# A Flamingo layer on one core: the maximum tiles run 16 instead of 26 tiles ahead of their group

## The chip, the cores and the metric

The kernel runs on one core of a Trainium2 chip. The metric is the device time of one execution in microseconds (us), taken as the median of several runs.

## What is computed

The reference is a gated cross-attention layer, followed by a mixture of experts, for four sequences of 512 tokens and width 256. Cut to what matters here:

```python
def attention(x, cross_input):                    # 16 heads of 16
    att = einsum('bhqd,bhkd->bhqk', q, k) * scale
    att = where(causal, att, -inf)
    y = einsum('bhqk,bhkd->bhqd', softmax(att), v)
    attc = einsum('bhqd,bhkd->bhqk', qc, kc) * scale
    y = y + einsum('bhqk,bhkd->bhqd', softmax(attc), vc)
    return y @ Wp + bp

x = x + tanh(g_xattn[0]) * attention(layernorm(x), ctx_512)
x = x + tanh(g_ffn[0]) * experts_top2(layernorm(x))   # router, 8 experts, gelu
```

The softmax over self scores is causal, the one over cross scores is over all 512 keys. Both subtract the row maximum before the exponential.

## The kernel before, in words

The program has three parts. First come the layer norm, the transposes and the projections of the four batches. Then comes attention. Last are the experts, with the routed tokens in 39 slots.

**Attention.** It goes batch by batch (b = 0 to 3), in each batch over four groups of four heads (g = 0 to 3), and in each group over eight units. Units 0 to 3 are the self half: key tile kt against the queries from kt on, so they are 512, 384, 256 and 128 columns wide. Units 4 to 7 are the cross half, all 512 wide. This text writes (b, g) for a group and u for a unit. A unit has, on TensorE, the scores of two pairs of heads (L1679), to each of which a second matmul adds the negated row maximum (L1682, out of `maxrow`), and the values of the unit before it (L1636). ScalarE takes the exponential of each pair (L883, two per unit) and GpSimd zeroes the triangle of a self unit (L742).

**Maximum tiles.** The row maxima need the scores a first time. `max_tiles` (L157) lists 26 tiles for a group: four `below31` (TensorE L1532, then VectorE L1027 and L1028), two `below2` (L1532, then L1030), four `diagonal` (L1545 and four times L1532, then L1034) and 16 `cross` (L1537, then L1024). In the texts they are called B, b, D and c. At the first c of a group a small operation, L1022, joins the maxima of the blocks below the diagonal. When all 26 are reduced, TensorE turns the maxima (`turn_max`, four transposes, L1588) and VectorE copies them into `maxrow` (L1038). TensorE starts a group only once its `maxrow` is there (L1665).

**The ring.** These tiles and the other small pieces go through three banks in a ring. TensorE writes a tile only when VectorE has read the tile three places in front of it (L1581). The other pieces are `turn_self` and `turn_cross` (transposes of an output, L1593; VectorE L1043 to L1052), `turn_y`, `turn_x2`, `project`, `route` and `rank`, of which groups 0, 1 and 2 of every batch but the first have their share. The pieces `turn_max`, `project` and `route` carry a number q: the tiles between the last one that they need and themselves. TensorE waits ahead of the piece until VectorE has read that last one (L1586). A q of 1 makes TensorE catch VectorE up almost entirely, a large q costs no wait.

**What sets the order.** The order is written out by hand in tables. `FIRST`, `SHARED` and `FINAL` say how many maximum tiles each of the eight units of a group takes, for batch 0, batches 1 and 2, and batch 3. `turn_unit` says in which unit the turn for the next group stands. `step_tiles` (L172) fills the units from one stream of maximum tiles, group after group. TensorE and VectorE both follow it, each in order, so a wait of one holds everything behind it. In a unit the tiles are cut in three pieces (L1672): one after the first pair of scores, one or two after the second, the rest after the values.

**Elsewhere.** ScalarE converts a tile of expert weights in unit 5 (L899), and GpSimd then subtracts it from the fp32 tile (L769). SyncE loads the q and k of a group for the next batch one group after the slot is free (`load_group`, L508).

Of the kernel before, what the change touches and what calls it, by code (L numbers as in the profile page):

```python
# [19 lines left out]
def flamingo_layer(nc, x, ctx_512, g_xattn, g_ffn, Wk, bk, Wq, bq, Wv, bv, Wck, bck, Wcq, bcq,  # L20
# [15 lines left out]
    G = H // 4  # L36
# [59 lines left out]
    with ExitStack() as whole:  # L96
# [54 lines left out]
        NM = 26  # L151
        PER_STEP = NM + 3
# [10 lines left out]
        assert len(max_tiles(0)) == NM  # L165


        FIRST = [[3, 5, 4, 4, 4, 5, 5, 4]] + 3 * [[4, 4, 3, 3, 4, 5, 5, 4]]
        SHARED = [[4, 4, 2, 1, 2, 2, 3, 3], [4, 4, 3, 2, 1, 4, 4, 4], [4, 4, 2, 2, 3, 5, 4, 4], [4, 4, 3, 2, 3, 5, 4, 4]]
        FINAL = [[1, 1, 1, 1, 1, 2, 2, 2], [3, 3, 3, 3, 3, 1, 1, 0], [4, 4, 4, 4, 4, 4, 0, 0], 8 * [0]]  # L170

        def step_tiles(g, first, last):  # L172

            table = FIRST if first else FINAL if last else SHARED
            stream = [tile for ahead in range(1 if first else 2, 4 if last else 6) for tile in max_tiles(ahead % G)]
            turn_unit = ([6, 5, 3, 3] if first else [1, 5, 6, 3] if last else [1, 3, 3, 3])[g]
            at = sum(sum(row) for row in table[:g])
            units = []  # L180
            for u in range(8):
                tiles = stream[at:at + table[g][u]]
                at += table[g][u]
                if u == turn_unit and not (last and g == G - 1):
                    tiles.insert(0 if u == 1 else 2, ("turn_max", g + 1, None))
                if u == 2 and not (g == 0 and first):
                    tiles.insert(0, ("turn_cross", g - 1, 0))
                if g == 0 and not first:
                    tiles[2:2] = {3: [("turn_y", 0, None), ("turn_y", 1, None)], 4: [("project", 0, None)]}.get(u, [])
                    if u == 5:  # L190
                        tiles.insert(1, ("project", 1, None))
                if g == 1 and not first:
# [30 lines left out]
        first_tiles = max_tiles(0) + [("turn_max", 0, 0)]  # L223
        EARLY = [0] + (NPT - 1) * [1] + TT * [4]
        EARLY.append(AHEAD - sum(EARLY))
        FIRST_BATCH = AHEAD + NM + G * PER_STEP - 1
        PER_BATCH = G * PER_STEP + FINISH + 1

        def ring_index(b, n):

            ring = AHEAD + n if b == 0 else b * PER_BATCH + (FIRST_BATCH - PER_BATCH + n)
            return ring, RING_BANK + ring % RING

        def turned(b, g, half, last):
# [12 lines left out]
            step = [one for tiles in step_tiles(G - 1, False, False) for one in tiles]
            return ring_index(b, step.index(tile) + 1 - len(step))[0]
# [1554 lines left out]
```

How the kernel before makes its waits and increments, by code:

```python
        def wait(eng, s, value):  # L100
            if not (isinstance(value, int) and value <= 0):
                eng.wait_ge(s, value)
# [389 lines left out]
            def store(sp, b):  # L493
                for n in range(NPT):
                    sp.wait_ge(s_pjlo, b * NPT + n + 1)
                    w, j = n // KT // 2, n % KT
                    if n // KT % 2 == 0:
                        sp.dma_start(q_dram[b, :, :, :, :, w, j].rearrange("g h d l n -> (g h d) l n"),
                                     pj_out[:, b % 2 * NPT + n]).then_inc(s_projout[b], 16)
                    else:
                        for again in range(2):
                            sp.dma_start(k_dram[b, :, :, :, again, :, w, j].rearrange("g h d l n -> (g h d) l n"),
                                         pj_out[:, b % 2 * NPT + n]).then_inc(s_projout[b], 16)
# [1 line left out]
            @block.sync  # L506
# [27 lines left out]
                def load_x(b):  # L534
                    sp.wait_ge(s_xn, b)
                    sp.dma_start(x_in[:], x_rows[b].rearrange("t p c -> p t c")).then_inc(s_x, 16)
# [1 line left out]
                def projections(b):  # L539
                    sp.wait_ge(s_tr, b * 3 + 3)
                    sp.dma_start(ctx_in[:], ctx_rows[b + 1].rearrange("t p c -> p t c")).then_inc(s_ctx, 16)
                    store(sp, b)
# [15 lines left out]
                projections(1)  # L559
                load_x(3)
                sp.wait_ge(s_projout[0], 16 * NST)
                for g in range(2):
# [111 lines left out]
            @block.gpsimd  # L674
# [47 lines left out]
                pool.wait_ge(s_tbp, 16 * 9 + 1)
```

## Time and profile before

| | |
|---|---|
| median of 3 runs | 623.89 us (623.29 to 623.95) |
| the profiled execution, its own time | 623.06 us |
| its span in the trace | 621.2 us |
| TensorE busy | 555.3 us (89%) |
| VectorE busy | 505.7 us (81%) |
| ScalarE busy | 368.9 us (59%) |
| attention, first to last exponential | 93.7 to 472.8 us |

The profile shows one execution. The span is the time between the first and the last instruction in the trace, and 1.9 us of the execution's own time lie outside it. Busy shares are averages over the three parts, so they say little about attention alone. There, the start of the first exponential of a group (L883) marks the group's start, and from one such start to the next is a group's time.

### The profile page before, as it was taken

To read this page: it belongs to the slowest core of one execution; us is meant where nothing else is said; L and a number is where in the kernel's file an instruction comes from. 1 tells how busy PE (TensorE), PEld (TensorE's weight loads), DVE (VectorE), ACT (ScalarE), POOL (GpSimd) and SP (SyncE) were. 2 spreads that over 40 slices of the span, in tenths; PEclk is the share of its full clock that TensorE was granted. 3 is DMA by queue.
4 is the path that set the end of the run, shared out by engine and by line. 5 is a ranking of instruction groups with operands and counts; after the bars stand their busy time and mean duration, and the time that the engine had idled before them with its cause. 6 is when DMAs were issued, how large, how long until landed. Compare 5 with 4: busy or idle time off the path is not lost.

```text
span 621.2 us, 13857 instructions
## 1 busy us (share of the span) xinstructions
PE 555.3 (89%) x5236; PEld 291.2 (47%) x5236; DVE 505.7 (81%) x1159; ACT 368.9 (59%) x540; POOL 212.3 (34%) x281
## 2 busy tenths in 40 slices
PE   3999978899999899999899999999888978999980
PEld 2555333333233343343433333433324977899980
DVE  4676798899998899989898998787834798777877
ACT  4545515655665566567557657567578654566651
POOL 5200002133123232752241652252661366733330
PEclk9999999999999999999999999999999998999996
DMA  7879898199963142143131231131024223332376
GB/s 161 277 237 363 301 263 205 44 279 285 255 202 103 35 136 88 50 137 100 39 137 35 93 130 55 66 103 35 26 69 144 87 63 101 105 97 87 102 256 220
DMA packets 71761, 86.47 MB, mean 139 GB/s; under 512 B 8368, under 2 KB 63280, under 8 KB 71696
## 3 DMA queue, kind: packets, MB, share of 16 engines
q1 hardware_dynamic: 68288, 76.27, 41.0%
q0 software_dynamic: 3408, 9.33, 4.4%
q8 instruction: 42, 0.69, 0.5%
q14 instruction: 23, 0.19, 0.1%
HBM read 43.03 MB, written 42.55 MB: 138 GB/s over the span
## 4 chain that ended last, share of the span: by engine, by line
PE 57%; DVE 26%; issue 5%; POOL 5%; ACT 4%; DMA 2%; DVEq 0%; SPq 0%; POOLq 0%; ACTq 0%
PE bank L1636 11%; DVE negmax L1024 10%; PE bank L1722 6%; PE bank L1732 5%; PE bank L1532 5%; PE bank L1537 4%; PE bank L1679 4%; PE bank L1511 4%; PE bank L1682 4%; PE bank L1545 3%; PE bank L1518 2%; PE bank L1593 2%; POOL xs_dram L785 2%; ACT probs_mem L883 2%; PE bank L1557 2%
## 5 line engine op out<-in xcount | busy, mean ns | idle before, releaser
L883 ACT ACTIVATE probs_mem<-bank 128x1024 f32<-128x1024 f32 (+3 forms) x256 | 211.5, 864 | 141.6 <-PE bank L1682 140.3
L1024 DVE TENSOR_REDUCE negmax<-bank 128x1 f32<-128x512 f32 x256 | 159.5, 681 | 4.1 <-PE bank L1537 3.4
L1636 PE MATMUL bank<-probs_mem,v_all 128*32 128x512 f32 (+3 forms) x1024 | 115.9, 524 | 3.7 <-POOL probs_mem L742 2.5
L1679 PE MATMUL bank<-qk 64*128 64x512 f16 (+3 forms) x512 | 116.8, 343 | 1.3 <-ACT probs_mem L883 1.0
L1682 PE MATMUL bank<-maxrow,pick 64*128 64x512 f16 (+3 forms) x512 | 114.8, 338 | 0.0
L1537 PE MATMUL bank<-qk 64*128 64x512 f16 x256 | 86.9, 383 | 11.7 <-DVE negmax L1024 9.5
L741 POOL TENSOR_TENSOR pool_tick<-half_neg 128x1 f32<-128x1 f32 x64 | 12.5, 195 | 183.4 <-ACT probs_mem L883 182.7
L796 POOL DMA_INDIRECT ys_dram<-v_all,target x39 | 44.9, 1152 | 67.4 <-DVE target L1349 43.5
L1732 PE MATMUL bank<-qk,v_all 128*128 128x256 f16 x468 | 58.8, 276 | 9.0 <-DVE v_all L1354 9.0
L1537 PEld LDWEIGHTS bank<-qk 64*128 64x128 f16 x256 | 22.5, 93 | 84.0 <-DVE negmax L1024 59.1
L1722 PE MATMUL bank<-v_all,qk 128*128 128x128 f16 x936 | 58.9, 219 | 1.3 <-ACT v_all L910 1.3
L1532 PE MATMUL bank<-qk 64*128 64x128 f16 (+2 forms) x448 | 57.4, 243 | 1.5 <-DVE negmax L1024 0.4
L1722 PEld LDWEIGHTS bank<-v_all,qk 128*128 128x128 f16 x936 | 54.2, 98 | 1.6 <-ACT v_all L910 1.6
L1340 DVE COPY qk<-arena 128x4096 f16 x39 | 51.9, 1333 | 2.6 <-issue 1.5
L1034 DVE TENSOR_REDUCE negmax<-bank 128x4 f32<-128x512 f32 x64 | 42.9, 686 | 12.6 <-PE bank L1532 10.2
L769 POOL TENSOR_TENSOR arena<-w_early,arena 128x1024 f16<-128x1024 f32 x16 | 34.1, 2133 | 54.4 <-ACT arena L899 54.3
L1732 PEld LDWEIGHTS bank<-qk,v_all 128*128 128x128 f16 x468 | 44.3, 99 | 15.4 <-DVE v_all L1354 10.5
L1532 PEld LDWEIGHTS bank<-qk 64*128 64x128 f16 x448 | 26.6, 94 | 43.6 <-issue 23.1
L1679 PEld LDWEIGHTS bank<-qk 64*128 64x128 f16 x512 | 33.8, 94 | 26.5 <-issue 10.5
L1682 PEld LDWEIGHTS bank<-maxrow,pick 64*128 64x128 f16 x512 | 38.6, 95 | 12.4 <-issue 0.3
L1511 PE MATMUL bank<-arena,probs_mem 128*128 128x512 f16 x168 | 39.7, 388 | 3.7 <-ACT v_all L847 3.7
L742 POOL TENSOR_SCALAR_AFFINE_SELECT probs_mem<-probs_mem 128x512 f32<-128x512 f32 x64 | 40.7, 636 | 0.0
(217 smaller groups left out, 796.4 us busy)
## 6 DMA issues: line engine op xcount, KB each, us to landing
xs_dram<-xn SPq DMA_DIRECT2D x16, 1028.0 KB, 16.3
k_dram<-arena SPq DMA_DIRECT2D x32, 256.0 KB, 3.1
qk<-q_dram SPq DMA_DIRECT2D x16, 512.0 KB, 4.3
qk<-k_dram SPq DMA_DIRECT2D x16, 512.0 KB, 5.0
w_early<-in_L_ffn_w_dram SPq DMA_DIRECT2D x16, 512.0 KB, 3.8
v_all<-xs_dram SPq DMA_DIRECT2D x39, 128.5 KB
q_dram<-arena SPq DMA_DIRECT2D x16, 256.0 KB, 3.1
probs_mem<-ys_dram SPq DMA_DIRECT2D x6, 512.0 KB, 7.0
```

The source lines that it names most:

```text
L796: pool.indirect_dma_start(ys_dram[:, :], bass.IndirectOffsetOnAxis(ap=target[:, s:s + 1], axis=0), y_sb[:, s % RB, :], None).then_inc(s_ys ...
L883: act.activation(probs[:, u % 4, 2 * pair:2 * pair + 2, 0:n], bank[:, 2 * pair:2 * pair + 2, 0:n], ACT.Exp).then_inc(s_exp, 1)
L1024: ins = dve.tensor_reduce(negmax[:, par, q, c:c + 1], bk_, X, ALU.max, negate=True)
L1340: dve.tensor_copy(w_slot[:, s % RB].rearrange("p a l n -> p (a l n)"), we[:, bass.ds(e, 1)].rearrange("p e a l n -> p (e a l n)")).then_in ...
L1511: last = pe.matmul(bank[:, 3 + n % 4, :], w[:, at + k, m], a[:, k if nk > 1 else KT, :], start=(i == 0), stop=(i == len(passes) - 1))
L1532: return pe.matmul(bk_[:, to:to + keys.stop - keys.start], q_st[rows_of(j), slot, 0, j // 2, q * P:(q + 1) * P], k_st[rows_of(j), slot, 0, ...
L1537: return pe.matmul(bk_, q_st[rows_of(a), slot, 1, a // 2, q * P:(q + 1) * P], k_st[rows_of(a), slot, 1, a // 2, :], start=True, stop=True)
L1636: last = pe.matmul(bank[32 * j:32 * j + 32, SUM_BANK, q0:T], v_all[:, b if g >= 0 else b - 1, half, kt, h:h + 32], probs[:, kt, j, 0:T - q ...
L1679: pe.matmul(bank[:, j, 0:T - q0], k_st[rows_of(j), g, half, piece, kt * P:(kt + 1) * P], q_st[rows_of(j), g, half, piece, q0:T], start=Tru ...
L1682: last = pe.matmul(bank[:, j, 0:T - q0], pick[rows_of(j), 2 * half + j // 2, :], maxrow[rows_of(j), g % 2, q0:T], start=False, stop=True)
L1722: last = pe.matmul(bank[:, 2 + s % 2, m * P:(m + 1) * P], w_slot[:, s % RB, 0, w, at:at + P], xt[:, s % 2, 2 * a + k, :], start=(k == 0 an ...
L1732: last = pe.matmul(bank[:, 4 + s % 2, 0:C], h[:, s % 2, m, :], w_slot[:, s % RB, 1, w, m * C:(m + 1) * C], start=(m == 0 and h is h_hi and ...
```

## The change

The stream of maximum tiles for later groups runs 16 tiles further than the group's own batch needs, where it was 26. Batch 0 takes 120 maximum tiles where it took 130, batches 1 and 2 take 104 as before with the same numbers per unit, and batch 3 takes 62 where it took 52. The turns stand later, in units 7, 6, 5 and 5 of batch 0, in units 3, 6, 6 and 5 of batches 1 and 2, and in units 5, 6 and 6 of batch 3. The numbers in `SHARED` are the same, but the tiles that they take are other ones: each group now starts with c tiles of the next group, where it started in the middle of the stream.

```diff
-        FIRST = [[3, 5, 4, 4, 4, 5, 5, 4]] + 3 * [[4, 4, 3, 3, 4, 5, 5, 4]]
+
+        LEAD = 16
+        FIRST = [[3, 4, 4, 4, 4, 4, 4, 4]] + 2 * [[4, 4, 3, 3, 4, 4, 4, 4]] + [[4, 4, 3, 3, 4, 4, 4, 3]]
         SHARED = [[4, 4, 2, 1, 2, 2, 3, 3], [4, 4, 3, 2, 1, 4, 4, 4], [4, 4, 2, 2, 3, 5, 4, 4], [4, 4, 3, 2, 3, 5, 4, 4]]
-        FINAL = [[1, 1, 1, 1, 1, 2, 2, 2], [3, 3, 3, 3, 3, 1, 1, 0], [4, 4, 4, 4, 4, 4, 0, 0], 8 * [0]]
+        FINAL = [[2, 2, 2, 2, 2, 2, 1, 1], [4, 4, 3, 3, 3, 3, 2, 2], [4, 4, 4, 4, 4, 3, 1, 0], 8 * [0]]
...
-            stream = [tile for ahead in range(1 if first else 2, 4 if last else 6) for tile in max_tiles(ahead % G)]
-            turn_unit = ([6, 5, 3, 3] if first else [1, 5, 6, 3] if last else [1, 3, 3, 3])[g]
-            at = sum(sum(row) for row in table[:g])
+            stream = [tile for ahead in range(1, 4 if last else 6) for tile in max_tiles(ahead % G)]
+            turn_unit = ([7, 6, 5, 5] if first else [5, 6, 6, 3] if last else [3, 6, 6, 5])[g]
+            at = (0 if first else LEAD) + sum(sum(row) for row in table[:g])
...
-        FIRST_BATCH = AHEAD + NM + G * PER_STEP - 1
+        FIRST_BATCH = AHEAD + LEAD + G * PER_STEP - 1
```

Line numbers of the changed kernel are four higher from here on (L1024 becomes L1028, L1038 becomes L1042). The order that results is shown at three places, all on VectorE, where each tile is one or two rows and TensorE has the same order.

The end of group (0, 0), before: the 16 c of group 1, one B of group 2, the copy of the turned maxima, three more B, then `turn_self`.

```order
L1024 TENSOR_REDUCE negmax<-bank 128x1 x16
L1027 TENSOR_REDUCE negbelow<-bank 128x1
L1028 TENSOR_REDUCE negbelow<-bank 128x1
L1038 CAST maxrow<-bank 128x512
L1027 TENSOR_REDUCE negbelow<-bank 128x1
L1028 TENSOR_REDUCE negbelow<-bank 128x1
L1027 TENSOR_REDUCE negbelow<-bank 128x1
L1028 TENSOR_REDUCE negbelow<-bank 128x1
L1027 TENSOR_REDUCE negbelow<-bank 128x1
L1028 TENSOR_REDUCE negbelow<-bank 128x1
L1043 RECIPROCAL rec<-bank 128x16
L1049 TENSOR_TENSOR y<-bank,rec 128x4x64
```

The same place now:

```order
L1028 TENSOR_REDUCE negmax<-bank 128x1 x16
L1031 TENSOR_REDUCE negbelow<-bank 128x1
L1032 TENSOR_REDUCE negbelow<-bank 128x1
L1047 RECIPROCAL rec<-bank 128x16
L1053 TENSOR_TENSOR y<-bank,rec 128x4x64
L1031 TENSOR_REDUCE negbelow<-bank 128x1
L1032 TENSOR_REDUCE negbelow<-bank 128x1
L1031 TENSOR_REDUCE negbelow<-bank 128x1
L1032 TENSOR_REDUCE negbelow<-bank 128x1
L1042 CAST maxrow<-bank 128x512
L1031 TENSOR_REDUCE negbelow<-bank 128x1
L1032 TENSOR_REDUCE negbelow<-bank 128x1
```

The copy moved behind `turn_self` and three B. Its q goes from 1 to 4.

The start of group (1, 0), before: the B of group 2, the copy for group 1, then b and D and `turn_cross`.

```order
L1028 TENSOR_REDUCE negbelow<-bank 128x1
L1027 TENSOR_REDUCE negbelow<-bank 128x1
L1028 TENSOR_REDUCE negbelow<-bank 128x1
L1038 CAST maxrow<-bank 128x512
L1030 TENSOR_REDUCE negbelow<-bank 128x2 x2
L1034 TENSOR_REDUCE negmax<-bank 128x2x2 x2
L1043 RECIPROCAL rec<-bank 128x16
L1052 TENSOR_TENSOR part<-bank,rec 128x256
L1034 TENSOR_REDUCE negmax<-bank 128x2x2 x2
```

The same place now:

```order
L1028 TENSOR_REDUCE negmax<-bank 128x1 x11
L1047 RECIPROCAL rec<-bank 128x16
L1056 TENSOR_TENSOR part<-bank,rec 128x256
L1028 TENSOR_REDUCE negmax<-bank 128x1 x2
L1031 TENSOR_REDUCE negbelow<-bank 128x1
L1032 TENSOR_REDUCE negbelow<-bank 128x1
L1042 CAST maxrow<-bank 128x512
L1058 CAST yt_hi<-bank 128x512
L1061 TENSOR_TENSOR yt_lo<-bank,yt_hi 128x512
L1058 CAST yt_hi<-bank 128x512
L1061 TENSOR_TENSOR yt_lo<-bank,yt_hi 128x512
```

Units 0 to 2 now hold c of group 1 alone, and the turn, with q 1 where it had 4, stands in unit 3 right in front of the two `turn_y`.

The second half of group (3, 1), before: 15 c, the two `turn_x2` among them, then B and the copy.

```order
L1024 TENSOR_REDUCE negmax<-bank 128x1 x7
L1043 RECIPROCAL rec<-bank 128x16
L1052 TENSOR_TENSOR part<-bank,rec 128x256
L1024 TENSOR_REDUCE negmax<-bank 128x1 x8
L1059 CAST x2t<-bank 128x512
L1062 TENSOR_TENSOR x2t<-bank,x2t 128x512
L1059 CAST x2t<-bank 128x512
L1062 TENSOR_TENSOR x2t<-bank,x2t 128x512
L1024 TENSOR_REDUCE negmax<-bank 128x1
L1027 TENSOR_REDUCE negbelow<-bank 128x1
L1028 TENSOR_REDUCE negbelow<-bank 128x1
L1038 CAST maxrow<-bank 128x512
```

The same place now:

```order
L1028 TENSOR_REDUCE negmax<-bank 128x1 x2
L1047 RECIPROCAL rec<-bank 128x16
L1056 TENSOR_TENSOR part<-bank,rec 128x256
L1028 TENSOR_REDUCE negmax<-bank 128x1 x8
L1063 CAST x2t<-bank 128x512
L1066 TENSOR_TENSOR x2t<-bank,x2t 128x512
L1063 CAST x2t<-bank 128x512
L1066 TENSOR_TENSOR x2t<-bank,x2t 128x512
L1028 TENSOR_REDUCE negmax<-bank 128x1 x6
L1068 MEMSET tick 128x1
L1069 COPY lg<-bank 128x32
L1042 CAST maxrow<-bank 128x512
```

Two b and four D, which group (3, 0) had before, now come ahead of these rows in group (3, 1), and the copy follows the last c and `route`. Its q is 1 before and after.

## Rows read from the trace of the kernel before

**Rows 1.** The page's first part: engines, busy us, share of the span, instructions.

```profile
PE 555.3 (89%) x5236; PEld 291.2 (47%) x5236; DVE 505.7 (81%) x1159; ACT 368.9 (59%) x540; POOL 212.3 (34%) x281
```

**Rows 2.** Windows by group: stretch, us, busy and (count) of PE, PEld, DVE, ACT, POOL; clock, DMA, GB/s.

```profile
93.71:119.26 25.55, 22.37 (x192) 8.33 (x189) 21.14 (x42) 14.39 (x18) 5.24 (x9) 1.00 0.56 140
...
144.29:169.25 24.96, 22.66 (x198) 8.39 (x195) 23.10 (x43) 15.04 (x19) 8.23 (x11) 1.00 1.07 275
169.25:192.67 23.42, 22.46 (x199) 8.26 (x196) 22.17 (x43) 15.37 (x19) 5.93 (x10) 1.00 0.62 173
...
218.67:243.03 24.36, 23.65 (x225) 9.41 (x221) 21.78 (x44) 16.35 (x20) 7.97 (x11) 1.00 0.33 109
...
266.64:288.93 22.29, 22.15 (x196) 8.34 (x193) 20.46 (x40) 14.82 (x19) 10.03 (x15) 1.00 0.31 101
...
385.30:409.27 23.97, 22.79 (x209) 10.05 (x206) 16.77 (x42) 14.86 (x19) 6.95 (x11) 1.00 0.13 45
409.27:429.97 20.70, 19.80 (x192) 7.63 (x188) 16.65 (x44) 15.76 (x20) 7.96 (x11) 1.00 0.31 103
```

**Rows 3.** Groups of instructions in attention: count, busy us, mean ns, idle before, releaser.

```profile
L1024 DVE TENSOR_REDUCE negmax<-bank 128x1 f32<-128x512 f32 x240 | 149.6, 681 | 3.9 <-PE bank L1537 3.4
...
L1034 DVE TENSOR_REDUCE negmax<-bank 128x4 f32<-128x512 f32 x60 | 40.4, 687 | 12.6 <-PE bank L1532 10.2 <-PE bank L1537 1.9
...
L1537 PEld LDWEIGHTS bank<-qk 64*128 64x128 f16 x240 | 21.3, 93 | 78.8 <-DVE negmax L1024 54.1 <-DVE negmax L1034 4.7 <-issue 3.9
```

**Rows 4.** Timeline of VectorE: ten c tiles in a row (start us, us).

```profile
166.88 6.25 DVE L1024 TENSOR_REDUCE negmax<-bank 128x1 f32<-128x512 f32 x10
```

**Rows 5.** Timeline of TensorE in (0, 2): two D, later two c.

```profile
156.63 0.39 PE L1545 MATMUL bank<-future,ident_bf 128*128 128x512 bf16 x1
...
157.28 0.39 PE L1545 MATMUL bank<-future,ident_bf 128*128 128x512 bf16 x1
...
164.63 0.39 PE L1537 MATMUL bank<-qk 64*128 64x512 f16 x2
```

**Rows 6.** Timeline of ScalarE: starts of units (first exponential) in several groups.

```profile
144.29 1.94 ACT L883 ACTIVATE probs_mem<-bank 128x1024 f32<-128x1024 f32 x2 [0.66 <-PE bank L1682]
...
146.67 1.51 ACT L883 ACTIVATE probs_mem<-bank 128x768 f32<-128x768 f32 x2
...
428.00 3.90 ACT L883 ACTIVATE probs_mem<-bank 128x1024 f32<-128x1024 f32 x4 [1.52 <-PE bank L1682]
```

**Rows 7.** Waits of TensorE in (0, 2): us in total, times, longest us.

```profile
PE bank L1537 <- DVE negmax L1024: 1.0, 1, 1.0
PE bank L1588 <- DVE negmax L1024: 0.8, 1, 0.8
```

**Rows 8.** Waits of TensorE in (0, 0).

```profile
PE bank L1588 <- DVE negmax L1024: 0.4, 1, 0.4
```

**Rows 9.** Timeline in (0, 2), and VectorE in (1, 0): L1022 beside a long GpSimd operation, and without.

```profile
160.51 2.12 POOL L769 TENSOR_TENSOR arena<-w_early,arena 128x1024 f16<-128x1024 f32 x1 [5.28 <-ACT arena L899]
...
161.55 1.11 DVE L1022 TENSOR_TENSOR negmax<-negmax,negbelow 128x12 f32<-128x12 f32 x1
...
202.53 0.17 DVE L1022 TENSOR_TENSOR negmax<-negmax,negbelow 128x12 f32<-128x12 f32 x1
```

**Rows 10.** ScalarE in the self half: unit 3 of (1, 3), unit 3 of (3, 3), next starts.

```profile
274.79 0.38 ACT L883 ACTIVATE probs_mem<-bank 128x256 f32<-128x256 f32 x1 [1.87 <-PE bank L1682]
...
277.89 1.94 ACT L883 ACTIVATE probs_mem<-bank 128x1024 f32<-128x1024 f32 x2 [2.01 <-PE bank L1682]
...
461.41 0.66 ACT L883 ACTIVATE probs_mem<-bank 128x256 f32<-128x256 f32 x2 [1.40 <-PE bank L1682]
...
463.48 1.94 ACT L883 ACTIVATE probs_mem<-bank 128x1024 f32<-128x1024 f32 x2 [1.41 <-PE bank L1682]
```

**Rows 11.** ScalarE in (0, 1): unit 6 and the start of unit 7.

```profile
135.62 1.02 ACT L883 ACTIVATE probs_mem<-bank 128x1024 f32<-128x1024 f32 x1 [0.66 <-PE bank L1682]
...
141.69 1.02 ACT L883 ACTIVATE probs_mem<-bank 128x1024 f32<-128x1024 f32 x1 [3.10 <-PE bank L1682]
```

More of the change, by code:

```diff
@@ L165, in flamingo_layer @@
         assert len(max_tiles(0)) == NM
-        FIRST = [[3, 5, 4, 4, 4, 5, 5, 4]] + 3 * [[4, 4, 3, 3, 4, 5, 5, 4]]
+        LEAD = 16
+        FIRST = [[3, 4, 4, 4, 4, 4, 4, 4]] + 2 * [[4, 4, 3, 3, 4, 4, 4, 4]] + [[4, 4, 3, 3, 4, 4, 4, 3]]
         SHARED = [[4, 4, 2, 1, 2, 2, 3, 3], [4, 4, 3, 2, 1, 4, 4, 4], [4, 4, 2, 2, 3, 5, 4, 4], [4, 4, 3, 2, 3, 5, 4, 4]]
-        FINAL = [[1, 1, 1, 1, 1, 2, 2, 2], [3, 3, 3, 3, 3, 1, 1, 0], [4, 4, 4, 4, 4, 4, 0, 0], 8 * [0]]
+        FINAL = [[2, 2, 2, 2, 2, 2, 1, 1], [4, 4, 3, 3, 3, 3, 2, 2], [4, 4, 4, 4, 4, 3, 1, 0], 8 * [0]]
+        assert sum(map(sum, FIRST)) == G * NM + LEAD and sum(map(sum, SHARED)) == G * NM
+        assert sum(map(sum, FINAL)) == (G - 1) * NM - LEAD
         def step_tiles(g, first, last):
             table = FIRST if first else FINAL if last else SHARED
-            stream = [tile for ahead in range(1 if first else 2, 4 if last else 6) for tile in max_tiles(ahead % G)]
-            turn_unit = ([6, 5, 3, 3] if first else [1, 5, 6, 3] if last else [1, 3, 3, 3])[g]
-            at = sum(sum(row) for row in table[:g])
+            stream = [tile for ahead in range(1, 4 if last else 6) for tile in max_tiles(ahead % G)]
+            turn_unit = ([7, 6, 5, 5] if first else [5, 6, 6, 3] if last else [3, 6, 6, 5])[g]
+            at = (0 if first else LEAD) + sum(sum(row) for row in table[:g])
             units = []
```

## The prediction, made blind

> **What bounds attention now.** I began with the page's first part: TensorE is busy for 89% and VectorE for 81% of the span [rows 1]. That is an average over three parts, so next I cut attention into its 16 groups. In a group of batch 0 VectorE works for 21.14 to 23.10 us, and TensorE shows about as much, out of 23.42 to 25.55 us; in batch 3 VectorE works for only 16.77 of 23.97 us and 16.65 of 20.70 us [rows 2]. ScalarE is at some 15 us everywhere. So VectorE and TensorE bound attention together, batch 0 is the fullest on both, and batch 3 has VectorE time to spare. The waits say how the two hold each other: the weight load of a cross tile (c) stood 54.1 us in all behind an L1024, that is behind the ring, while VectorE stood only 3.9 us ahead of L1024 [rows 3]. The clock is at its upper level in every group (1.00 in rows 2), so it plays no part.
>
> **Prices of a tile.** On VectorE ten c in a row take 6.25 us [rows 4], the last one 0.68 of it, so one takes (6.25 - 0.68) / 9 = 0.62 us. On TensorE a c is cheap: two on different halves of the rows run together in 0.39 us [rows 5]. A diagonal tile (D) has five matmuls and takes 157.28 - 156.63 = 0.65 us there [rows 5]. A unit with four c took 146.67 - 144.29 = 2.38 us; one with none took 429.97 - 428.00 = 1.97 us [rows 6, 2]. So four c in a unit that had none cost 0.41 us, 0.10 each, and one in a full unit up to 0.62.
>
> **Term 1: batch 0 takes ten c less.** The closest pair is group (0, 3) with 32 maximum tiles in 23.42 us and (1, 3) with 29 in 22.29 us; neither has pieces besides the turns, and their D stand in nearly the same units, 3 and 4 and 2 and 3 [rows 2]. That is 1.13 / 3 = 0.38 us a tile, between the 0.10 and the 0.62 above, and I take it: 10 x 0.38 = -3.8 us. The bounds are -1.0 and -6.2.
>
> **Term 2: batch 3 takes ten more.** Group (3, 0) goes from 11 to 14 tiles but gives its four D and two b away and gets c: on TensorE at least four times 0.65 go and ten c come, on VectorE it adds 3 x 0.62 where 7.2 us are idle. I take 0. Group (3, 1) goes from 17 tiles to 24, among them the four D. Group (1, 1) with 26 tiles, four D among them, and the same other pieces took 24.36 us against 20.70 [rows 2]: 3.66 / 9 = 0.41 a tile, so 7 x 0.41 = +2.8 us. Group (3, 2) has the same 24 tiles in nearly the same units, and (3, 3) has none: nothing. The bounds are +0.7 (7 x 0.10) and +6.2 (10 x 0.62).
>
> **Term 3: waits that go.** In batch 0 the turns stood one tile behind the last maximum they need (q of 1, 2, 1, then 8), and TensorE waited 0.4 us at the turn of (0, 0) and 0.8 at that of (0, 2) [rows 8, 7]. Now the q are 4, 3, 3 and 7: -1.2 us. In (0, 2) there is also a collision: L1022 took 1.11 us instead of 0.17, from 161.55 to the end of GpSimd's L769 (160.51 + 2.12), and TensorE waited 1.0 us behind it [rows 9, 7]. L1022 follows the D and moves to unit 0 of that group, away from L769: -0.9 us. Together -2.1 us; if L1022 finds another such operation, -1.2.
>
> **Term 4: waits that come.** In (1, 0) and (2, 0) the turn's q falls from 4 to 1, just ahead of the two `turn_y`. I take the 0.4 us of [rows 8] for each, between 0 and the 0.8 of [rows 7]: +0.8. At the end of (0, 0) the copy is the third-last tile, and the next group waits for it: no row shows this; it is at most one copy (0.69), and I take 0.2, since two tiles are issued meanwhile. Behind that wait stand all scores of (0, 1), and ScalarE behind them. In (0, 3) L1022 moves to unit 6, where L769 runs: +0.4, half of the 0.9 above. Sum +1.4 us, bounds 0 and +3.2 (0.8 twice, 0.7, 0.9). The turns of the other groups have q of 5 to 7 and cost nothing, because VectorE is never more than three tiles behind; were it not for that, each would be a wait like those of batch 0.
>
> **Term 5: the same tiles in other units.** In batches 1 and 2 each group keeps its number of tiles, but B, b and D leave the self half (units 1 to 4) for units 4 to 7, and c take their places. There is a pair for this: (0, 2) and (0, 3) hold the same kinds of tiles, 32 each, with the D in unit 5 and in units 3 and 4. They took 24.96 and 23.42 us [rows 2], 1.54 us apart, and the turn's wait of 0.8 and the collision's 0.9 explain 1.7 of it. So the place of the D itself cost nothing: I take 0. The bounds are -2 (the VectorE idle time ahead of D, 12.6 us over 60 of them [rows 3], is 0.21 each, and 32 D move: a third of 6.7 saved) and +6.6 (rival C).
>
> **Loads and the end.** The q and k of a group are now read ten tiles later, and their loads stand where they stood, so no tile waits for one more than before; if a load were late now, it would be less late then. Nothing is moved on the queues of SyncE and GpSimd. The routing in (3, 2) and the experts keep their order.
>
> **Sum.** -3.8 + 2.8 - 2.1 + 1.4 + 0 = -1.7 us. The profiled execution took 623.06 us (span 621.2), 0.8 below the median, so it should come out near 621.4, and the median at 623.9 - 1.7 = 622.2 us.
>
> **Rival A, VectorE alone sets the pace.** Then batch 0 saves 0.62 a tile and batch 3, where VectorE idles, pays 0.10: -6.2 + 0.7 - 2.1 + 1.4 = -6.2, so 617.7 us. For it speak the 54.1 us behind the ring [rows 3]; against it that (0, 3) and (1, 3) differ by 0.38 a tile and not 0.62, and that a D held TensorE for 0.65 us. The Trainium skill (Perfetto Trace Analysis, Identifying the Most-Contended Engine) says that matmul busy time is no measure of how near TensorE is to its limit, and that its weight loads' busy share is; by that rule it is at 47% [rows 1] and VectorE, at 81%, is the most contended, which would make this rival the forecast. The pairs of groups bear it out in part only.
>
> **Rival B, nothing to measure.** Work is only moved: TensorE has the same matmuls in batch 3 that it had in batch 0, and the waits that go are paid back at the new turns. That is so where a tile saved in batch 0 is worth 0.28 us, still between 0.10 and 0.62, which gives -2.8 + 2.8, and where terms 3 and 4 come to -1.4 and +1.4: 623.9 us. For it speaks that term 2 and term 1 are of one size already; against it that batch 0 is the fuller one on VectorE.
>
> **Rival C, slower: batches 1 and 2 pay in every group.** Unit 3 of (1, 3), with two D and a turn, took 277.89 - 274.79 = 3.10 us; a unit 3 with nothing in it, in (3, 3), still took 463.48 - 461.41 = 2.07 [rows 10]. Now unit 3 holds two c. TensorE's load there falls by 1.9 us (two D, a turn of about 0.6) and rises by 0.4, but the unit can only shrink by 1.0: 0.45 us lost per group. In the second half the D pile up with the turn and `turn_self`, as in unit 6 of (0, 1), with four D, a b and `turn_self`: 141.69 - 135.62 = 6.07 us [rows 11], where 1.97 + 4 x 0.65 + 0.25 + 0.6 = 5.4: 0.65 more. That is 1.1 us in each of six groups (1 to 3 of two batches), 6.6 us, if nothing like it was lost before; half of it, 3.3, is nearer, as the D had their idle time before too. Then -1.7 + 3.3 = +1.6: 625.5 us. It decides from 0.3 us a group on (1.7 / 6). Against it stands the pair of term 5.
>
> **That it doesn't do what it says** can be left out: the order shows the tiles and copies moved.
>
> **Chances.** Forecast 0.40, A 0.12, B 0.20, C 0.28. A measurement of this kernel can tell about 0.2%, 1.2 us, from no change. The forecast is faster by more than that in three of four cases (0.30) and else within it; B is within it, but for 0.05 on the faster side; C is slower in 0.27. With A that makes faster 0.47, same 0.26, slower 0.27. The likeliest case alone reaches from 620.5 to 623.5 (term 1 at 0.5 and 0.25 a tile gives -1.2 and +1.3, and terms 3 and 4 may add half a microsecond). The range for 8 in 10 takes in half of A and most of C (4.6 of its 6.6 us): 618.8 to 626.8 us.
>
> **What would show it.** Right: groups (0, 0) to (0, 3) shorter by some 5 us together, with no wait of L1592 on VectorE in (0, 0) and (0, 2) and a short L1026 in (0, 2); (3, 1) near 23.5 us and (3, 0) near 24; the sum over batches 1 and 2 within 2 us of before. Rival A shows as batch 0 shorter by 8 us and batch 3 longer by under 1; C as units 5 to 7 of batches 1 and 2 longer by more than units 0 to 4 are shorter. The forecast is wrong if batches 1 and 2 together move by more than 2 us, or if (3, 1) goes beyond 24.5.

## The result, and the profile after

| | before | changed |
|---|---|---|
| median, the two kernels on one chip | 623.61 us (622.59 to 624.1) | 627.15 us (622.04 to 628.64) |
| ratio, 95% interval | | 1.004 [1.0025, 1.0055] |
| profiled execution, own time; span | 623.06; 621.2 us | 627.25; 625.4 us |
| batch 0, start of its first exponential to that of the next batch | 98.96 us | 93.57 us |
| batch 1, the same | 96.26 us | 98.12 us |
| batch 2, the same | 96.37 us | 99.36 us |
| batch 3, to the end of its last exponential | 87.37 us | 91.21 us |

The changed kernel is slower, by 3.5 us in the medians. The prediction was 622.2 us and faster, in a range up to 626.8, so sign and range both missed. Batch 0 gave what was forecast, 5.4 us. All the rest gave it back, 8.7 us in batches 1 to 3, and the stretch behind attention took 1.4 us more. That last part can't be put down to the change: this stretch took from 147.8 to 149.9 us in the traces of this case, 148.6 in the kernel before and 149.9 here, and the order there is the same in all of them.

The first part of the page of the changed kernel, and the row of granted clocks in its 40 slices:

```profile
PE 557.1 (89%) x5236; PEld 293.4 (47%) x5236; DVE 506.8 (81%) x1159; ACT 368.8 (59%) x540; POOL 212.0 (34%) x281
...
PEclk9999988999999999999999899999899999899996
```

Nothing here differs enough from [rows 1] to explain a sign. The windows by group do (columns as in [rows 2]); these are the changed kernel's groups (0, 0), (0, 2), (0, 3), (1, 0), (1, 1), (1, 2), (1, 3), (2, 2), (3, 0), (3, 1) and (3, 2):

```profile
93.25:117.09 23.84, 22.86 (x184) 8.72 (x182) 18.77 (x38) 14.49 (x19) 5.25 (x9) 0.87 0.60 148
...
140.94:164.33 23.39, 22.82 (x201) 8.62 (x201) 20.86 (x42) 15.29 (x19) 8.24 (x11) 1.00 1.09 274
164.33:186.82 22.49, 22.02 (x195) 8.25 (x192) 20.37 (x40) 15.10 (x20) 5.92 (x10) 1.00 0.79 211
186.82:212.73 25.91, 24.22 (x219) 10.80 (x216) 22.65 (x52) 15.10 (x20) 6.91 (x11) 1.00 0.20 65
212.73:236.65 23.92, 23.12 (x224) 9.56 (x221) 21.14 (x43) 15.97 (x20) 7.96 (x11) 1.00 0.32 109
236.65:262.30 25.65, 23.02 (x199) 8.08 (x196) 23.55 (x61) 15.20 (x19) 12.48 (x16) 1.00 0.24 83
262.30:284.94 22.64, 21.60 (x195) 8.25 (x192) 20.73 (x40) 15.09 (x19) 10.03 (x15) 1.00 0.27 94
...
334.77:361.67 26.90, 24.48 (x203) 8.56 (x200) 23.65 (x61) 15.20 (x20) 12.32 (x16) 0.94 0.24 79
...
384.31:407.31 23.00, 21.85 (x193) 9.33 (x191) 18.72 (x43) 14.88 (x19) 6.96 (x11) 1.00 0.17 63
407.31:431.10 23.79, 23.08 (x222) 9.43 (x218) 19.99 (x40) 16.15 (x21) 7.96 (x11) 1.00 0.23 74
431.10:457.38 26.28, 23.50 (x195) 8.16 (x191) 21.99 (x65) 15.25 (x19) 12.32 (x16) 0.94 0.12 41
```

And (1, 2) of the kernel before:

```profile
243.03:266.64 23.61, 22.90 (x199) 8.31 (x196) 22.60 (x61) 15.19 (x19) 12.46 (x16) 1.00 0.25 84
```

Batches 1 and 2 are not longer everywhere. (1, 0), (1, 1) and (1, 3) move by -0.1, -0.4 and +0.4 us. The whole loss sits in the third group: (1, 2) goes from 23.61 to 25.65 us and (2, 2) from 23.72 to 26.90. In (1, 2) VectorE is busy for 23.55 us where it was for 22.60, with the same 61 instructions: an operation has become longer. The count tells that no work was added.

The timeline of (1, 2) in the changed kernel, engines mixed, shows which one (start us, us, engine, line):

```profile
246.29 0.69 DVE L1028 TENSOR_REDUCE negmax<-bank 128x1 f32<-128x512 f32 x1 [0.20 <-PE bank L1541]
...
246.61 2.35 POOL L765 TENSOR_TENSOR xa<-xa,tbp 128x1024 f32<-128x1024 f32 x1
...
246.90 2.15 DVE L1143 TENSOR_TENSOR v_all<-v_all 128x64 f32<-128x64 f32 x1
...
249.08 0.22 DVE L1146 TENSOR_REDUCE v_all<-v_all 128x8 f32<-128x64 f32 x1
...
249.42 0.68 DVE L1028 TENSOR_REDUCE negmax<-bank 128x1 f32<-128x512 f32 x1
```

The same place in the kernel before:

```profile
253.11 2.35 POOL L761 TENSOR_TENSOR xa<-xa,tbp 128x1024 f32<-128x1024 f32 x1
...
254.33 1.21 DVE L1139 TENSOR_TENSOR v_all<-v_all 128x64 f32<-128x64 f32 x1
...
255.57 0.22 DVE L1142 TENSOR_REDUCE v_all<-v_all 128x8 f32<-128x64 f32 x1
```

L1143 is the multiply in `destinations`, which picks each routed token's row out of `rank`. VectorE does it in unit 3 of the third group. L765 is GpSimd's addition of the projection's bias to `xa`, also in the third group behind unit 3. Both stand in the unit in which they stood. But counted from the start of the group VectorE comes to the multiply after 10.25 us instead of 11.30 (246.90 - 236.65, 254.33 - 243.03), while the addition starts within 0.1 us of where it did, after 9.96 and 10.08. So the multiply now starts 0.29 us into the long addition where it started 1.22 us into it, and it ends with it both times: 246.61 + 2.35 = 248.96 against 246.90 + 2.15 = 249.05, and 253.11 + 2.35 = 255.46 against 254.33 + 1.21 = 255.54. By itself it takes 0.22 us. These are its four occurrences in the changed kernel and in the kernel before (shortest, median, longest, in ns):

```profile
L1143 DVE TENSOR_TENSOR v_all<-v_all x4: 224/1654/2152, 246.9 to 518.0; 128x64 f32<-128x64 f32 x4
```

```profile
L1139 DVE TENSOR_TENSOR v_all<-v_all x4: 224/1182/1235, 254.3 to 515.1; 128x64 f32<-128x64 f32 x4
```

So the hold has doubled, from 1.0 to 1.9 us. It has the form of the L1022 collision in [rows 9]: two inputs out of SBUF on VectorE, a long GpSimd operation with inputs there beside it. The Trainium skill (SBUF — State Buffer, Who interferes with whom) says of VectorE and GpSimd that a VectorE instruction with two SBUF inputs contends with a GpSimd instruction that reads SBUF, and that the one that comes second is fully blocked until the first is through. The ends above agree with that within 0.1 us.

What stands behind the multiply on VectorE now are c tiles, and TensorE waits for them at the ring. Its longest wait between 236 and 260 us (us in total, times, longest us):

```profile
PE bank L1536 <- DVE negmax L1028: 1.8, 1, 1.8
```

In (2, 2) there is the same wait, and the granted clock falls behind it. TensorE's windows ahead of, in and behind the wait, and the rest of the group:

```profile
344.50:346.70 2.20, 2.19 (x22) 0.66 (x18) 2.19 (x2) 1.69 (x2) 2.20 (x2) 1.00 0.00 0
346.70:348.47 1.77, 0.00 (x1) 0.03 (x2) 1.70 (x5) 1.66 (x3) 0.94 (x3) 1.00 0.00 0
348.47:352.00 3.53, 3.53 (x18) 0.93 (x18) 3.03 (x8) 1.53 (x2) 2.66 (x3) 0.52 0.24 77
352.00:361.67 9.67, 9.47 (x82) 3.85 (x79) 7.53 (x15) 4.53 (x6) 3.10 (x2) 1.00 0.28 83
```

TensorE was idle for 1.77 us, and then ran at 1.2 GHz (0.52 of full speed, with the edges of the window) through 3.5 us in which it was busy all the time. The same wait in (1, 2) was not followed by this: that group's clock is 1.00. That is most of the difference between 25.65 and 26.90 us; without a hold (2, 2) is 0.1 us longer than (1, 2).

The third group of batch 3 has the meeting in both kernels alike: there the multiply takes 1.16 us. This is (3, 2) before:

```profile
429.97:454.54 24.57, 22.47 (x197) 8.15 (x195) 21.11 (x50) 15.24 (x19) 12.34 (x16) 1.00 0.10 31
```

The 26.28 us shown for it above hold a stretch of low clock; at full clock (first experiment) it took 24.82 us.

### The profile page after: what moved, and what is told of

It is laid out like the page before. It is cut to its first block, busy times and chain, and to the rows that moved or that the text cites. A ratio compares the mean times of both kernels' runs of the same rounds, so it can differ in the third digit from the quotient of the medians.

```text
span 625.4 us, 13857 instructions
## 1 busy us (share of the span) xinstructions
PE 557.1 (89%) x5236; PEld 293.4 (47%) x5236; DVE 506.8 (81%) x1159; ACT 368.8 (59%) x540; POOL 212.0 (34%) x281
## 4 chain that ended last, share of the span: by engine, by line
PE 63%; DVE 24%; issue 4%; ACT 3%; POOL 3%; DMA 1%; DVEq 1%; SPq 0%; POOLq 0%; ACTq 0%
PE bank L1640 13%; DVE negmax L1028 8%; PE bank L1736 6%; PE bank L1726 6%; PE bank L1683 5%; PE bank L1541 5%; PE bank L1686 5%; PE bank L1536 5%; PE bank L1515 4%; PE bank L1549 3%; PE bank L1597 3%; PE bank L1522 2%; PE bank L1561 2%; ACT probs_mem L887 2%; PE bank L1592 2%
## 5 line engine op out<-in xcount | busy, mean ns | idle before, releaser
L1028 DVE TENSOR_REDUCE negmax<-bank 128x1 f32<-128x512 f32 x256 | 160.3, 683 | 6.8 <-PE bank L1541 6.2
L1640 PE MATMUL bank<-probs_mem,v_all 128*32 128x512 f32 (+3 forms) x1024 | 118.4, 535 | 5.7 <-ACT probs_mem L887 3.3
L1536 PE MATMUL bank<-qk 64*128 64x128 f16 (+2 forms) x448 | 59.7, 247 | 5.9 <-DVE negmax L1028 3.8
L1038 DVE TENSOR_REDUCE negmax<-bank 128x4 f32<-128x512 f32 x64 | 42.6, 687 | 14.1 <-PE bank L1536 13.3
```

What stands on the lines that cost most here:

```text
L1028: ins = dve.tensor_reduce(negmax[:, par, q, c:c + 1], bk_, X, ALU.max, negate=True)
L1536: return pe.matmul(bk_[:, to:to + keys.stop - keys.start], q_st[rows_of(j), slot, 0, j // 2, q * P:(q + 1) * P], k_st[rows_of(j), slot, 0, ...
L1640: last = pe.matmul(bank[32 * j:32 * j + 32, SUM_BANK, q0:T], v_all[:, b if g >= 0 else b - 1, half, kt, h:h + 32], probs[:, kt, j, 0:T - q ...
```

## The experiments

**The changed kernel again.** No edit, to see how firmly the numbers stand.

> The changed kernel once more, as the base of this set. In its profile groups (1, 2) and (2, 2) took 25.65 and 26.90 us where the kernel before took 23.61 and 23.72, and the granted clock was 0.50 in four stretches before the last one (10.2, 3.4, 3.4 and 3.4 us) where the kernel before had two (3.4 and 3.4). Collision theory: VectorE's first operation of the routing destinations (L1143) is held 2.15 us by GpSimd's L765 in both groups, in every run. Clock theory: the runs' times fall with their mean granted clock, near 622.5 us at 0.983 and near 627.3 us at 0.975. Pile-up theory (D, B, the turn and turn_self in units 5 to 7): the same group times, without need of the clock.

Measured: 626.03 us (621.62 to 627.9), ratio 1.003 [1.0008, 1.0051]. Its groups (1, 2) and (2, 2):

```profile
236.31:263.19 26.88, 24.52 (x199) 8.45 (x196) 23.77 (x61) 15.20 (x19) 12.46 (x16) 0.94 0.23 79
335.67:362.64 26.97, 24.61 (x203) 8.52 (x200) 23.65 (x61) 15.20 (x19) 12.32 (x16) 0.94 0.24 79
```

Here both have the low clock. The hold of the multiply (2151 ns at most) is the same, so the hold is fixed and the clock behind it is not.

**The multiply a unit earlier**, in the changed kernel:

```
-                                if g == 2 and u == 3:
+                                if g == 2 and u == 2:
                                     destinations(b - 1, ...)
```

> The changed kernel with the routing destinations (three small VectorE operations in group 2 of batches 1 to 3) at the end of unit 2 instead of unit 3, so that they run before GpSimd's L765 begins. Collision theory: L1143 takes some 0.2 us instead of 2.15, groups (1, 2) and (2, 2) fall by about 2 us each, to 23.6, and the low-clock stretch in (2, 2) goes: the median falls by 4 to 6 us, to 621 to 623. Pile-up theory: both groups stay above 25 us and the median within 1 us of the changed kernel's.

Measured: 618.98 us (617.86 to 619.63), ratio 0.9923 [0.9909, 0.9938]. The multiply takes 224 to 226 ns in all four places. (1, 2) and (2, 2), and the waits of TensorE in (1, 2):

```profile
236.46:259.88 23.42, 22.77 (x199) 8.26 (x196) 21.60 (x61) 14.97 (x20) 12.47 (x16) 1.00 0.24 84
332.35:355.87 23.52, 22.83 (x203) 8.32 (x200) 21.62 (x61) 14.97 (x19) 12.32 (x16) 1.00 0.26 89
```

```profile
PE bank L1541 <- DVE negmax L1028: 0.4, 2, 0.2
PE bank L1549 <- DVE negbelow L1032: 0.2, 1, 0.2
```

This is more than the 4 to 6 us that were expected. One small operation moved is worth some 7 us, and turns the change's sign. (1, 2) at full clock goes from 25.65 to 23.42: 2.2 us for the hold. At the low clock it stood at 26.88: 1.2 us more.

**The same edit in the kernel before.**

> The same edit in the kernel before, where L1139 took 1.21 us of which about 1.0 was waiting for GpSimd. Collision theory: group 2 of each of batches 1 to 3 can fall by at most 1.0 us, so -1 to -3 us together. Pile-up theory: no change. If it gains as much here as in the changed kernel, then the collision does not set the two apart.

Measured: 623.49 us (621.61 to 625.39), 0.9995 [0.9981, 1.0008]. (1, 2) took 23.52 us, (2, 2) 23.65. In these two groups the hold of 1.0 us was there before and cost at most 0.1 us each, so there the collision became expensive through the change. (3, 2) can't be read here, as it had a stretch of low clock (24.65 us at 0.93); the last experiment reads it.

**The other partner away.** In the changed kernel GpSimd's addition moves a group ahead, to (b, 1):

```
-                        if g == 2:
+                        if g == 1:
                             pool.wait_ge(s_xa, b * 16 + 16)
                             pool.tensor_tensor(xa[:], xa[:], tbp..., ALU.add)
```

> The changed kernel with GpSimd's addition L765 (2.35 us) in group 1 instead of group 2, and the destinations where they were: the other partner of the collision is moved. Collision theory: L1143 takes some 0.2 us, and groups (1, 2) and (2, 2) fall by 2 us as in the run with the early destinations, if L765 finds no other VectorE operation to hold in group 1. Pile-up theory: no change in group 2.

Measured: 618.55 us (618.0 to 618.94), 0.9918 [0.9904, 0.9933]. The multiply takes 214 to 226 ns. (1, 2) and (2, 2):

```profile
237.13:260.85 23.72, 22.86 (x199) 8.07 (x196) 21.63 (x61) 14.98 (x19) 10.15 (x15) 1.00 0.28 90
333.32:357.14 23.82, 22.96 (x203) 8.17 (x200) 21.63 (x61) 14.97 (x20) 10.01 (x15) 1.00 0.25 89
```

VectorE's order is untouched here, and the loss goes all the same. So it is the meeting of the two, not the place of the multiply among VectorE's tiles.

**The turns alone.** The kernel before takes only the new turn units of batches 0 to 2; the lead stays 26.

```
-            turn_unit = ([6, 5, 3, 3] if first else [1, 5, 6, 3] if last else [1, 3, 3, 3])[g]
+            turn_unit = ([7, 6, 5, 5] if first else [1, 5, 6, 3] if last else [3, 6, 6, 5])[g]
```

> The kernel before (26 tiles ahead) with only the turns moved: units 7, 6, 5, 5 in batch 0 and 3, 6, 6, 5 in batches 1 and 2, where each has a q of 7 to 19. It prices the waits at the turns alone. The prediction's term 3 says 1.2 us less in groups (0, 0) and (0, 2), batches 1 and 2 unchanged within 0.5 us a batch. If the turns were what made batch 0 short, most of the 5.4 us that the changed kernel saved there would show here; if it was the ten tiles, at most 1.5.

Measured: 625.03 us (623.42 to 626.25), 1.0022 [1.0012, 1.0032]. The profiled execution was one of the fastest, with 623.61 us, so the trace shows less of the loss than the medians. In it batch 0 took 97.04 us, 1.9 less, though its first group had a clock of 0.96 against 1.00 before; term 3 had put 2.1 on all waits that go. But batches 1 and 2 were expected unchanged within half a microsecond and lost 1.3 us each. Of this, 0.85 us is in (1, 2), where the multiply now takes 1.8 us instead of 1.2: with the turn gone from unit 3, VectorE comes to it 0.6 us earlier in the group, and the addition covers more of it. A late turn alone lengthens the hold. That the 0.85 us come from the hold is likely but not shown, since no run has these turns without it. The rest is 0.06 to 0.27 us in each of the other groups.

**The turns of batches 1 and 2 earlier again**, in the changed kernel: `[3, 6, 6, 5]` becomes `[3, 5, 5, 4]`.

> The changed kernel with the turns of groups 1, 2 and 3 of batches 1 and 2 a unit earlier (units 5, 5 and 4), which makes q 1, 2 and 2 instead of 6, 7 and 5. If a q of 1 or 2 costs what it did in batch 0 before (0.4 to 0.8 us a turn), the six turns add 2 to 4 us to those groups, unless the waits are hidden beside TensorE's queue; if the pile-up in unit 6 costs, taking the turn out of it gives 0.3 to 0.6 us back in each. The collision of L1143 with L765 stays as it is.

Measured: 627.11 us (624.96 to 627.72), 1.0052 [1.0034, 1.007]. As a whole this does nothing, but its groups move: (1, 1) 24.85 us (+0.93) and (1, 3) 21.99 (-0.65); the third groups keep their loss, at the low clock both (27.14 and 27.74). The turn in the last group can stand earlier with profit, that of (1, 1) can't; in the third groups the hold and the clock cover what it does.

**The diagonals of (0, 2) earlier**, in the kernel before, for term 3's second half. (0, 2) takes a tile more in unit 4 and one less in unit 6, so that L1022 no longer falls into GpSimd's L769:

```
-        FIRST = [[3, 5, 4, 4, 4, 5, 5, 4]] + 3 * [[4, 4, 3, 3, 4, 5, 5, 4]]
+        FIRST = [[3, 5, 4, 4, 4, 5, 5, 4], [4, 4, 3, 3, 4, 5, 5, 4],
+                 [4, 4, 3, 3, 5, 5, 4, 4], [4, 4, 3, 3, 4, 5, 5, 4]]
```

> The kernel before with one tile of group (0, 2) moved from unit 6 to unit 4 (4, 4, 3, 3, 5, 5, 4, 4 instead of 4, 4, 3, 3, 4, 5, 5, 4), so that L1022 comes before GpSimd's L769 begins. Collision theory: L1022 takes 0.17 us instead of 1.11 and group (0, 2), 24.96 us before, falls by 0.5 to 0.9 us. If VectorE's other work hid that hold, it stays within 0.2 us.

Measured: 623.22 us (621.93 to 625.22), 0.9991 [0.9977, 1.0005]. The whole is within what can be told, but the group shows the effect. The rows of VectorE and GpSimd, and the window:

```profile
162.49 0.17 DVE L1022 TENSOR_TENSOR negmax<-negmax,negbelow 128x12 f32<-128x12 f32 x1 [0.62 <-PE bank L1537]
```

```profile
162.57 2.12 POOL L769 TENSOR_TENSOR arena<-w_early,arena 128x1024 f16<-128x1024 f32 x1 [6.26 <-ACT arena L899]
```

```profile
145.37:169.44 24.07, 22.58 (x198) 8.33 (x195) 22.32 (x43) 15.15 (x19) 8.23 (x11) 1.00 1.09 275
```

L1022 is now 0.08 us ahead of the long operation and takes 0.17 us. The group takes 24.07 us instead of the 24.96 of [rows 2]: 0.9 us, the size that term 3 had for this wait.

**Both partners moved**, the edits of the second and the fourth experiment together.

> The changed kernel with both partners moved: destinations at the end of unit 2 and L765 in group 1. If each alone removed all of the collision, both give no more than the better of the two (618.6 us), within 0.5 us; group (3, 2), which the early destinations left at 24.38 us and the early addition brought to 23.88, shows which of them its unit 3 waits for.

Measured: 618.32 us (618.19 to 618.71), 0.9917 [0.9903, 0.9931]. The two edits alone gave 618.98 and 618.55 us. Together they give next to nothing more, as it must be if both remove one and the same thing. Its batches 1 and 2 take 95.9 and 96.0 us, against 96.3 and 96.4 before.

**Half a dose.** The multiply is early in batch 2 only: `u == (2 if b == 2 else 3)`.

> The changed kernel with the destinations early in batch 2 alone, so that the hold of L1143 stays in group (1, 2) only. If each hold costs on its own, the gain is about half of the 7 us of the early destinations: 3 to 4 us, to 622 to 623 us, group (2, 2) at 23.5 us and (1, 2) at 25.6 or, with a low-clock stretch in it, 26.9.

Measured: 622.7 us (619.48 to 624.09), 0.9977 [0.996, 0.9993], between 618.98 (none held) and 626.03 to 627.15 (all held). Groups (1, 2) and (2, 2) in one and the same execution:

```profile
236.32:263.20 26.88, 24.52 (x199) 8.46 (x196) 23.76 (x61) 15.20 (x20) 12.47 (x16) 0.94 0.24 79
335.67:359.19 23.52, 22.83 (x203) 8.30 (x200) 21.62 (x61) 14.97 (x19) 12.31 (x16) 1.00 0.25 88
```

The held group has the loss and the low clock, the free one neither. Its 12 runs lie in two heaps: four at 619.5 to 620.8 us with a mean granted clock of 0.985 to 0.986, eight at 622.4 to 624.1 us with 0.976 to 0.980.

**The addition in four pieces**, at its old place in the changed kernel:

```
-                            pool.tensor_tensor(xa[:], xa[:], tbp..., ALU.add).then_inc(s_biased, 1)
+                            for t in range(TT):
+                                last_add = pool.tensor_tensor(xa[:, t, :], xa[:, t, :], tbp[:], ALU.add)
+                            last_add.then_inc(s_biased, 1)
```

> The changed kernel with GpSimd's addition L765 (one operation of 2.35 us) as four of a quarter each, at the same place and with the same work. If VectorE's operation waits for the end of the one GpSimd operation that runs, L1143 takes at most some 0.8 us instead of 2.15, and groups (1, 2) and (2, 2) fall by 1.3 to 2 us each: 619 to 622 us. If it is held for as long as GpSimd has such work in its queue, or shares the memory's speed with it, L1143 stays near 2 us and the time near 626.5.

Measured: 618.5 us (618.01 to 620.73), 0.9928 [0.9914, 0.9943]. The pieces and the multiply in (1, 2):

```profile
245.37 2.78 POOL L766 TENSOR_TENSOR xa<-xa,tbp 128x256 f32<-128x256 f32 x4
```

```profile
245.66 0.52 DVE L1144 TENSOR_TENSOR v_all<-v_all 128x64 f32<-128x64 f32 x1
```

The multiply comes 0.29 us into the chain, as it did into the whole addition, but is let through at the end of the first piece: 245.37 + 2.78 / 4 = 246.07, and it ends at 246.18. GpSimd works 0.43 us longer in all, and TensorE's wait is gone. (1, 2) took 24.20 us at a clock of 1.00: longer than the 23.42 with the multiply moved, far below 25.65. Whether the rest of 0.8 us comes from the shorter hold or from GpSimd's longer work isn't shown.

**The best version.** The fourth experiment's edit, and the turn of the last group of batches 1 and 2 in unit 4 instead of 5 (`[3, 6, 6, 4]`), the one part of the sixth that helped.

> A version that could beat both: the addition in group 1 as in the run with the early addition (618.6 us), and the turn of group 3 of batches 1 and 2 in unit 4 instead of 5, which took (1, 3) from 22.64 to 21.99 us in the run with the earlier turns. The turns of groups 1 and 2 stay late, since the earlier one cost 0.93 us in (1, 1). Expected: 0.65 us less in each of two groups, 617.3 us.

Measured: 616.96 us (616.78 to 617.3), 0.9896 [0.9882, 0.9911]. It beats both kernels. (1, 3) took 21.98 us instead of 22.64.

**The addition early in the kernel before**, so that change and no change can be compared without the collision.

> The kernel before with its L761 in group 1: the collision taken away as in the changed kernel, at 26 tiles ahead. It says what the 16 tiles are worth when neither kernel has the collision. The early destinations gave nothing here (623.5 us), so 623 to 624 us is expected; then the change without the collision is worth 5 us. A gain here like the changed kernel's (7 us) would say that the collision was dear before too.

Measured: 622.26 us (620.74 to 623.08), 0.9976 [0.9967, 0.9986]. This is 1.4 us below the 623.69 of the kernel before in the same set, where 623 to 624 had been expected. (1, 2) took 23.52 us, as in the third experiment. The gain is in (3, 2), with 23.63 us instead of 24.57: there the multiply took 1.16 us and TensorE waited 1.4 us behind it, now it takes 0.22 and TensorE waits 0.4. In the changed kernel the same edit takes (3, 2) from 24.82 to 23.88 us, also 0.94. So in this group the meeting was never free, and it cost both kernels the same.

Against the 618.55 of the changed kernel with the same edit, a lead of 16 tiles is worth 3.7 us. With the multiply moved instead, 623.49 against 618.98, it is worth 4.5 us.

## Why the prediction was wrong

**The step that failed** is the sentence "Nothing is moved on the queues of SyncE and GpSimd", and with it term 5, the same tiles in other units at 0. The sentence is true of the order and was taken for more than it says. GpSimd's addition is started by its own chain, the multiply by VectorE's. With other tiles in units 0 to 3 and the turn gone from there, VectorE comes to the multiply 1.05 us earlier, at the very start of the addition; the late turn alone makes 0.6 of it (fifth experiment). So the multiply was held for 1.9 us where the kernel before had 1.0, and this cost 2.2 us in (1, 2) at full clock, where term 5 had 0. The prediction had this mechanism in its hands, in term 3, as a thing to be removed. It looked for it only at L1022, not at the other VectorE operations with two SBUF inputs. The second, fourth, eighth, ninth and tenth experiment show it: either partner moved, or the addition cut, removes the loss, and half of the moves removes a half.

A second sentence failed with it: that the clock is at its upper level in every group and "plays no part". That was read off the kernel before. In the changed one a stretch at 1.2 GHz followed the hold in most groups, and in (1, 2) it cost 1.2 us.

**Why the shorter hold cost almost nothing before** in (1, 2) and (2, 2) is less firmly shown. That it did is shown (third experiment: 23.61 to 23.52 us). Two things differ now: the hold is 0.9 us longer, and behind it stand c tiles with one matmul each where there were D tiles with five. Two groups speak for the tiles. In the fifth experiment the hold is 1.6 us with the D still behind it: (1, 2) pays 0.85 us at most, and TensorE is never idle there for over 0.25 us. And (3, 2) has c tiles behind the multiply in both kernels, where a hold of 0.9 us costs 0.9 us (last experiment). No run put c tiles behind it in (1, 2) of the kernel before, so the split between the two stays open.

**What it cost in sum.** In (1, 2) 2.2 us at full clock, and 1.2 more where the low clock follows. In (2, 2), which no trace shows held at full clock, 3.4 us for both together (26.90 and 26.97 against 23.52). That is up to 6.9 us. With the 0.4 that (3, 2) gives back when the multiply moves (24.82 us in the first experiment, 24.38 in the second and eighth), and in some executions a low stretch there too (26.28 at 0.94), it is enough for the 7.0 to 8.2 us between 618.98 and the two medians of the changed kernel.

**Term 1 and term 3, batch 0.** Forecast were -3.8 - 2.1 + 0.6 = -5.3 us, measured -5.4. But the start of (0, 0) has a low clock of varying length in both kernels: 0.87 over that group in the changed kernel's profile, 1.00 in that of before. Compared at 1.00, with the tenth experiment, whose edit changes nothing in TensorE's and VectorE's order of batch 0, (0, 0) is this:

```profile
93.56:115.84 22.28, 20.40 (x184) 7.84 (x182) 18.78 (x38) 14.27 (x19) 5.24 (x9) 1.00 0.55 152
```

Batch 0 takes 22.28 + 23.86 + 23.39 + 22.49 = 92.02 us, 6.9 less than before. The groups tell where the forecast was too small. (0, 1) to (0, 3) have a clock of 1.00 in all kernels. They fell from 73.41 to 69.74 us; the late turns alone made 1.1 of it (72.33 in the fifth experiment), so seven tiles fewer and the new places of the D are worth 2.6. Up to 0.4 of that can be a rest of the L1022 collision, which took 0.52 us in (0, 2) of the fifth experiment. That leaves 0.31 to 0.37 us a tile, close to the 0.38 of term 1. In (0, 0), where three tiles went and the turn's wait of 0.4, 1.5 us were forecast and 3.3 measured. The fifth experiment took (0, 0) to 24.71 us at a clock of 0.96, so the turn there is worth at least 0.8 of these 3.3; the rest stays undivided. The mechanism was right, and the size too small in the first group. The agreement of 5.3 and 5.4 is an accident of the clock. As forecast, TensorE no longer waits for VectorE at L1592 in (0, 0) and (0, 2).

**Term 4** was too large. (1, 0) took 25.91 us and 26.00 before, so a q of 1 there cost nothing that shows in the group, though TensorE waits 0.6 us at that turn. The collision feared in (0, 3) did not occur; L1026 took 252 ns at most:

```profile
L1026 DVE TENSOR_TENSOR negmax<-negmax,negbelow x16: 171/173/252, 79.5 to 439.4; 128x12 f32<-128x12 f32 x16
```

**Term 2.** (3, 1) took 23.79 us, 3.1 more where 2.8 was forecast, within the 24.5 that was given as the limit. (3, 0) took 23.00 and gave 1.0 back where 0 was taken. Together +2.1 instead of +2.8.

**The rivals.** C had the right sign and nearly the right place, batches 1 and 2, but another mechanism: a pile-up of D and turns in units 5 to 7 of six groups. Without the collision these two batches take 95.9 and 96.0 us, less than before. So there is no pile-up that costs anything on balance, and term 5 is right in what it looked at. A said batch 0 would save 8 us and batch 3 pay less than 1: batch 0 lay between A and the forecast, batch 3 spoke against A. B, that the gains and losses cancel, fits neither sum: 3.5 us lost with the collision, some 4 gained without it.

**The terms without the collision.** With the same edit in both kernels the change is worth 4.5 us (multiply moved) or 3.7 (addition moved), where the sum said 1.7. Terms 1, 2 and 4 were each off in the same direction, and one term of +7 to +8 was missing.

**What stays open.** In seven third groups of batches 1 and 2 the multiply took more than 2 us, in the profile after and in the first, sixth and ninth experiment. Six of them had the low clock. Of the 21 such groups in the profile before and in the experiments where it was not, none had. In batches 1 and 2 that ties the low clock to the hold and to TensorE's idle 1.8 us behind it, but no run kept the hold with TensorE fed by other work, so it isn't shown which of the two it goes with. Nor is it shown what the seventh had different. Group (3, 2) says that it isn't the whole story: TensorE was idle for 1.4 us behind the multiply in seven traces, and in one of them the clock fell (the changed kernel's, 26.28 us). In the third experiment it fell there with the multiply not held, 0.35 us into an idle stretch of 0.7 us, the only one over 0.3 us in the group.

## What to carry to other kernels

When a change alters the pace of one engine, list the long GpSimd operations on SBUF and the VectorE operations with two SBUF inputs near them in time: that neither has moved in its own queue says nothing of where they meet, and a meeting that costs almost nothing yet shows in the profile as a short operation that ends together with a long one of the other engine. The remedies were cheap here, and either one was enough: move either partner by a unit or a group, or cut the long operation in pieces, since the hold lasts only until the end of the piece that is running. And a term that comes out as forecast should still be read at one granted clock before it counts as borne out.

## What the runs showed that was not expected

- A multiply of 0.22 us takes up to 2.15 us beside one GpSimd addition of 2.35 us, and 0.52 us beside the same addition in four pieces of 0.72 us.
- One idle stretch of TensorE of 1.8 us, in a part where it is otherwise busy, was followed in six groups of seven by a stretch at 1.2 GHz, and one of 1.4 us in one group of seven. In (1, 2) the low stretch cost 1.2 us, over half as much again as the 2.2 us of the hold itself.
- The same meeting cost 0.1 us in (1, 2) of the kernel before and 0.9 us in (3, 2), with a hold of 0.9 to 1.0 us in both.
- The changed kernel spreads widely from run to run (621.62 to 627.9 us, 622.04 to 628.64), and its times go with the mean granted clock: 622.04 us at 0.986, 628.64 at 0.973. Versions of it with the meeting removed or cut spread over 0.5 to 2.7 us, in 4 to 6 executions each, the kernel before over 1.5 to 3.4 in four sets.
- At the start of attention both kernels have a low clock whose length changes from run to run: (0, 0) of the changed kernel took 22.28 us at 1.00 and 23.84 at 0.87.
